# First attention of a two-layer decoder: four staging buffers for later pieces, the prefix product behind the projection, and 32-bit exponentials in an SBUF ring

### What does this kernel compute?

```python
x = _layernorm(x + _L0_attn_ref(x, w_attn, w_proj, adapter_wte, gating))   # the change is here
x = _layernorm(x + _L0_xattn_ref(x, ctx_4096, ...))   # fake-quantised x @ ctx
x = _layernorm(x + _L0_ffn_ref(x, W_base, ...))
x = _layernorm(x + _L1_attn_ref(x, Wq, Wkv, Wo))      # and two more blocks

def _L0_attn_ref(x, w_attn, w_proj, adapter_wte, gating):   # T 512, C 1024, 32 heads of 32
    qkv = einsum('btc,oc->bto', x, w_attn)
    q, k = _apply_rope(q, cos, sin), _apply_rope(k, cos, sin)
    attn = softmax(where(causal, q @ k.T / sqrt(hd), -inf))
    y = attn @ v
    # prefix: 10 adapter rows, projected by the same w_attn to ak, av
    ascores = gating[0] * softmax(q @ ak.T / sqrt(C))
    y = y + ascores @ av
    return einsum('btc,oc->bto', y, w_proj)
```

### What does the change do?

The pieces get four staging buffers in place of two: the two of before and the unused ends of the two tiles that hold the projection's split weights. Pieces 2 and 3, prepared in slots 18 to 22 before, now have the slots that pieces 4 and 5 had, and all later ones move back by one round of 16 slots, so that the last two fall in slots 124 to 128. A piece's load is issued 11 slots ahead of its use. TensorE does the prefix product behind its quarter of the projection instead of ahead of it. The 32-bit exponentials go to a ring of four tiles in SBUF (in memory that the second layer uses), so that new scores wait for the exponentials of the bank and no longer for the low half; ScalarE in turn waits for the low half before it writes a tile of the ring again. And ScalarE copies the first half of turned queries and keys behind a slot's exponentials and not ahead of them.

```diff
--- before.py
+++ after.py
@@ -127,11 +127,13 @@
         apT_h, apT_l = sb("apT_h", [P, 2, TT, P], F16), sb("apT_l", [P, 2, TT, P], F16)
         y, yz = sb("y", [P, 2, P], F32), sb("yz", [P, 2, P], F32)
         mask = yz[:, 0, :]
-
-        STAGING = 2
-        p_st = (m.xo[:, :], m.xoT[:, :, :].rearrange("p k t -> p (k t)"))
+        e32 = m.late[:, :].rearrange("p (u n) -> p u n", u=4)
+
+        STAGING, EARLY = 4, 2
+        spare = lambda a: a[:, :, :].rearrange("p k n -> p (k n)")[:, 2 * KT * QKV:].bitcast(F32)
+        p_st = (m.xo[:, :], m.xoT[:, :, :].rearrange("p k t -> p (k t)"), spare(m.wb_h), spare(m.wb_l))
         BASES = 3
-        b_st = (*p_st, r[:, :, :].rearrange("p t n -> p (t n)"))
+        b_st = (*p_st[0:2], r[:, :, :].rearrange("p t n -> p (t n)"))
         x_st = m.s1[:, 0:KT // 2, :].rearrange("p i (k t) -> p i k t", k=KT)
 
         const_in, q_in, x_in = sem("const_in"), sem("q_in"), sem("x_in")
@@ -191,15 +193,14 @@
 
 
         W_FIRST, W_AT = (8, 9, 10, 11), (1, 5, 7, 10)
-        LOADS = 4
+        LOADS = 11
         QUANT_AT = 10
 
         PIECES = 2 * KT
-        AT_FIRST = 4
-        PREP_AT = {12: ((0, 0), (0, 1)), 13: ((1, 0), (1, 1)), 18: ((2, 0),), 19: ((2, 1),), 21: ((3, 0),), 22: ((3, 1),)} | \
-            {ROUND * (1 + n // 2) + ((12, 13), (14, 16))[n % 2][h]: ((n + AT_FIRST, h),)
-             for n in range(PIECES - AT_FIRST) for h in range(2)}
-        LOAD_AT = {s + LOADS: n + STAGING for s, parts in PREP_AT.items() for n, h in parts if h and n + STAGING < PIECES}
+        PREP_AT = {12: ((0, 0), (0, 1)), 13: ((1, 0), (1, 1))} | \
+            {ROUND * (1 + n // 2) + ((12, 13), (14, 16))[n % 2][h]: ((n + EARLY, h),)
+             for n in range(PIECES - EARLY) for h in range(2)}
+        LOAD_AT = {s - LOADS: n for s, parts in PREP_AT.items() for n, h in parts if h == 0 and n >= EARLY}
 
 
 
@@ -249,8 +250,7 @@
                         .then_inc(turned[u % RING], 16)
 
                 def load_piece(n):
-                    if n >= STAGING:
-                        sp.wait_ge(p_done, 2 * (n - STAGING + 1))
+                    wait(sp, p_done, 2 * (n - STAGING + 1))
                     src = d["ctx_rows"][:, n, :] if n < KT else d["w_proj"][:, n - KT, :]
                     sp.dma_start(p_st[n % STAGING], src).then_inc(p_in[n % STAGING], 16)
 
@@ -278,7 +278,7 @@
                     sp.dma_start(dst[:, :], src.partition_broadcast(P)).then_inc(q_in, 16)
                 for n in range(4):
                     load_w(1, n)
-                for n in range(STAGING):
+                for n in range(EARLY):
                     load_piece(n)
                 for s in range(SLOTS):
                     if (u := unit(s, TURN)) is not None:
@@ -363,7 +363,7 @@
                         pe.wait_ge(qkt_lo, 2 * (g + 1))
                     if u == 0:
                         pe.wait_ge(masked, 2)
-                    wait(pe, exp_lo, u // 2 - 1)
+                    wait(pe, exp_done, u - 2)
                     for p in range(3):
                         for j in (u % G, u % G + 1):
                             rows = slice(j * HD, (j + 1) * HD)
@@ -432,7 +432,7 @@
                         pe.wait_ge(at_lo, NG)
                         pe.wait_ge(p_done, 2 * PIECES)
                     if n == 1 and k == 0:
-                        pe.wait_ge(exp_lo, UNITS // 2 - 1)
+                        pe.wait_ge(exp_done, UNITS - 2)
                     pe.wait_ge(yt_lo, TT * k + n + 1)
                     at = slice(ORDER[n] * P, (ORDER[n] + 1) * P)
                     for h in range(2):
@@ -460,10 +460,10 @@
                         scores(u)
                     if (u := unit(s, ATTEND)) is not None:
                         attend(u)
+                    if lg is not None:
+                        project(lg, s % ROUND // G, j * SHARE, (j + 1) * SHARE)
                     if j == 0 and (w := window(s, 2)) is not None:
                         prefix_attend(w)
-                    if lg is not None:
-                        project(lg, s % ROUND // G, j * SHARE, (j + 1) * SHARE)
                     if j == 0 and (w := window(s, 3)) is not None:
                         turn_y(w)
                     if lg is not None:
@@ -536,7 +536,8 @@
                 for s in range(SLOTS):
                     j, at, lg = s % G, s % ROUND, lg_of(s)
                     for part in qk_part(s - 1):
-                        qk_hi(*part)
+                        if part[1]:
+                            qk_hi(*part)
                     if (u := unit(s, EXP)) is not None:
                         n = key_len(u)
                         act.wait_ge(peaked, u // 2 + 1)
@@ -544,7 +545,11 @@
                             act.wait_ge(turned[u % RING], 16 * (u // RING))
                         shift = nmax[:, u % RING:u % RING + 1]
                         act.activation(probs[:, u % RING, 0:n], SC[u % 4][:, 0:n], ACT.Exp, bias=shift).then_inc(exp_hi, 1)
-                        act.activation(SC[u % 4][:, 0:n], SC[u % 4][:, 0:n], ACT.Exp, bias=shift).then_inc(exp_done, 1)
+                        wait(act, exp_lo, u // 2 - 1)
+                        act.activation(e32[:, u % 4, 0:n], SC[u % 4][:, 0:n], ACT.Exp, bias=shift).then_inc(exp_done, 1)
+                    for part in qk_part(s - 1):
+                        if part[1] == 0:
+                            qk_hi(*part)
                     for part in finished(s - 1):
                         evac(*part)
                     if (g := attending(s, PS_AT + 2)) is not None:
@@ -591,7 +596,7 @@
 
                     n, at = key_len(u), slice(u % RING, u % RING + 2)
                     dve.wait_ge(exp_done, u + 2)
-                    split_lo(dve, probs[:, at, n:2 * n], pair(u)[:, :, 0:n], 1.0, probs[:, at, 0:n]).then_inc(exp_lo, 1)
+                    split_lo(dve, probs[:, at, n:2 * n], e32[:, u % 4:u % 4 + 2, 0:n], 1.0, probs[:, at, 0:n]).then_inc(exp_lo, 1)
 
                 def normalise(w):
                     i, base = w % 2, 2 * w
@@ -1861,8 +1866,9 @@
         m.s1 = sb("s1", [P, KT, C], F32)
         parts = m.s1[:, :, :].rearrange("p k n -> p (k n)").bitcast(F16).rearrange("p (z k n) -> p z k n", z=2, k=KT)
         m.s1h, m.s1l = parts[:, 0], parts[:, 1]
-        m.kvw, m.kvT = sb("kvw", [P, KT, P], F32), sb("kvT", [P, T], F32)
-        m.rel, m.slopes = sb("rel", [P, T], F32), sb("slopes", [P, NH], F32)
+        m.late, m.slopes = sb("late", [P, KT * P + 2 * T], F32), sb("slopes", [P, NH], F32)
+        m.kvw = m.late[:, 0:KT * P].rearrange("p (k n) -> p k n", k=KT)
+        m.kvT, m.rel = m.late[:, KT * P:KT * P + T], m.late[:, KT * P + T:]
         with ExitStack() as layer0:
             sb0 = lambda n, s, t: layer0.enter_context(nc.sbuf_tensor(n, s, t))
             m.x = sb0("x", [P, TT, C], F32)
```

### What does the profiler show before the change?

The page is one execution under the profiler, slowest core; times in us unless marked ns, Lnnn a source line. Parts: engine busy times, 40 slices in busy tenths (PEclk is TensorE's granted clock), DMA queues, the critical chain, the costliest instruction groups (busy, mean ns, idle before and its releaser), DMA issues. The chain is left out here.

```text
span 593.3 us, 12932 instructions; the slowest of 8 cores (576.6 to 593.3 us)
## 1 busy us (share of the span) xinstructions
PE 514.3 (87%) x4919; PEld 319.3 (54%) x4926; DVE 426.6 (72%) x832; ACT 326.9 (55%) x686; POOL 249.8 (42%) x326
## 2 busy tenths in 40 slices
PE   3869799999999999987888999989968996898972
PEld 1444456566665556553434455555866774894430
DVE  3757768787878787868657788686448895875665
ACT  3558569686868686757425212331239992766120
POOL 2475667778787775220000021123427850405200
PEclk9998889999999999998899899999998998889977
DMA  8863977999898968967915070000299903449300
GB/s 210 260 170 92 201 172 154 162 189 182 155 196 149 207 106 152 205 136 152 165 53 156 0 284 2 1 0 1 68 359 301 316 25 127 186 187 202 83 0 36
DMA packets 101694, 86.08 MB, mean 145 GB/s; under 512 B 90240, under 2 KB 91776, under 8 KB 100096
## 3 DMA queue, kind: packets, MB, share of 16 engines
q1 hardware_dynamic: 98976, 72.28, 51.4%
q0 software_dynamic: 2464, 12.85, 8.6%
q10 hardware_dynamic: 192, 0.13, 0.1%
HBM read 66.10 MB, written 0.52 MB: 112 GB/s over the span
## 5 line engine op out<-in xcount | busy, mean ns | idle before, releaser
L325 PE MATMUL bank<-wb_h,xT 128*128 128x384 f16 x512 | 150.3, 339 | 11.5 <-DVE wb_l L76 9.6
L546 ACT ACTIVATE a_probs<-bank,a_nmax 128x128 f16<-128x128 f32 (+3 forms) x128 | 68.5, 535 | 37.3 <-DVE a_nmax L588 28.4
L325 PE MATMUL bank<-wb_l,xT 128*128 128x384 f16 x256 | 86.9, 339 | 0.0
L588 DVE TENSOR_REDUCE a_nmax<-bank 128x2 f32<-128x256 f32 (+3 forms) x64 | 52.5, 821 | 42.2 <-PE bank L374 41.8
L325 PEld LDWEIGHTS bank<-wb_h,xT 128*128 128x128 f16 x512 | 51.3, 100 | 43.0 <-DVE wb_l L76 11.6
L547 ACT ACTIVATE bank<-bank,a_nmax 128x128 f32<-128x128 f32 (+3 forms) x128 | 65.2, 509 | 0.0
L754 POOL TENSOR_TENSOR a_t<-a_qk,a_cos 128x256 f32<-128x256 f32 x32 | 25.6, 801 | 66.9 <-ACT a_qk L501 51.0
L76 DVE SCALAR_TENSOR_TENSOR a_probs<-bank,a_probs 128x256 f16<-128x256 f32 (+3 forms) x64 | 52.1, 815 | 0.6 <-ACT bank L547 0.6
L300 PE MATMUL bank<-a_v_h,a_probsT 128*128 128x33 f16 x320 | 37.9, 180 | 8.5 <-DMA a_probsT<-a_probs 7.3
L843 POOL TENSOR_TENSOR de_rstd<-de_ve,de_half 128x1 f32<-128x1 f32 x12 | 6.6, 552 | 86.8 <-DVE de_ve L824 86.8
L736 POOL TENSOR_TENSOR wb_l<-x,wb_h 128x768 f16<-128x768 f32 x24 | 39.8, 1657 | 2.0
(11 more groups left out here) (326 smaller groups left out, 1470.9 us busy)
## 6 DMA issues: line engine op xcount, KB each, us to landing
x<-in_w_attn POOLq DMA_DIRECT2D x24, 384.0 KB, 5.0
s<-in_w_q SPq DMA_DIRECT2D x1, 4096.0 KB, 14.1
l_s<-in_w_xq SPq DMA_DIRECT2D x4, 1024.0 KB, 10.3
l_s<-in_w_o SPq DMA_DIRECT2D x1, 4096.0 KB, 18.8
s<-in_w_xk SPq DMA_DIRECT2D x1, 4096.0 KB, 26.6
l_s<-in_ctxT SPq DMA_DIRECT2D x1, 4096.0 KB, 14.5
x<-in_w_attn SPq DMA_DIRECT2D x8, 384.0 KB, 7.4
l_s<-in_ctx_rows SPq DMA_DIRECT2D x1, 3072.0 KB, 9.8
```

What stands on the lines that cost most here:

```text
L325: mm = pe.matmul(LIN[i % 2][:, 0:QKV], m.xT[:, i, k, int(p == 2), :], (w_l if p == 1 else w_h)[:, lg % 2, k, :], start=(n == 0), stop=(n = ...
L546: act.activation(probs[:, u % RING, 0:n], SC[u % 4][:, 0:n], ACT.Exp, bias=shift).then_inc(exp_hi, 1)
L588: dve.tensor_reduce(nmax[:, u % RING:u % RING + 2], pair(u)[:, :, 0:key_len(u)], AX.X, ALU.max, negate=True).then_inc(peaked, 1)
```

### How long did it take before?

| | |
|---|---|
| time, median of 3 runs (588.72 to 593.52) | 588.73 us |
| profiled execution: its own time | 595.06 us |
| profiled execution: span of the slowest core | 593.3 us |
| spans of the eight cores | 576.6 to 593.3 us |
| TensorE (PE) busy | 514.3 us (87%) |
| VectorE (DVE) busy | 426.6 us (72%) |
| ScalarE (ACT) busy | 326.9 us (55%) |
| GpSimd (POOL) busy | 249.8 us (42%) |

### Did it help?

Change in run time: +1.7%.

| | before | after |
|---|---|---|
| time, median of 5 runs | 588.96 us (588.72 to 599.21) | 600.90 us (598.72 to 616.40) |
| ratio | | 1.0171, 95% interval 1.0119 to 1.0223 |
| profiled execution, span of the slowest core | 593.3 us | 599.1 us |
| spans of the eight cores, their median | 585.5 us | 592.2 us |
| VectorE busy | 426.6 us | 451.3 us |

The kernel became slower, by 7 to 13 us (the interval of the ratio times 589). In some executions of every kernel here the cores of a die run at a lower granted clock and take some per cent longer; the ratios leave these executions out, the medians and ranges do not. TensorE's busy time hardly changed (514.3 to 517.3 us); that of VectorE and GpSimd grew by 25 and 20 us, with the same number of instructions.

What follows compares the result with a forecast made beforehand. The prediction took TensorE as the limit of the attention stage; gains of 6.8 us (start), 2 us (middle) and 2 us (end) less 1 us gave 9.8 us, so 588.7 became 579 us, 8 in 10 between 573 and 586.

Steps and rivals of the forecast that it cites:

- exponentials written to SBUF should cost what they cost in the bank: Attention stage: writing the 32-bit exponentials to SBUF in place of a score bank adds no time; nothing in the sum.
- strongest way to a slower end: VectorE's some 60 low halves collide with GpSimd, a third of a microsecond each, half reaching TensorE: 590 to 595 us; chance 0.05.
- full 9.8 us of gains: Whole forecast gain, nearly all on TensorE's path in the attention stage: 6.8 + 2 + 2 - 1 us.
- TensorE is the limit: Attention stage, 90 to 240 us: TensorE's products and loads leave it almost no gaps.
- The gap near the start: Wait for piece 3 of the context rows goes: 4.2 us of TensorE's wait plus 2.6 us of lowered clock, 6.8 us.
- The middle: 95 to 240 us: TensorE's waits for prefix product (2.1 us) and score products (0.9 us) give at most 3.0, counted 2 us.
- The end of the stage: After the projections, scores waiting for the exponential alone let VectorE find its next scores ready; counted as 2 us.
- The 1 us taken back for the last two pieces: Last projecting round: the last two pieces now cost ScalarE and VectorE a few us of work there; 1 us subtracted.

### Why was the prediction wrong?

The forecast was 579 us, the measured time 600.9 us: slower by 1.7% (interval 1.2 to 2.2%) in place of faster by 1.7%. Inside the kernel a round is 16 slots of the schedule, in which one group of heads is projected; the last projection product comes at 251 us and the next stage starts at 339 us (medians over the cores, before).

**The main cause.** VectorE computes the low half of the probabilities from two operands, the 32-bit exponentials and their 16-bit half. Before, the first lay in a score bank and the second in SBUF; the change puts both in SBUF. From then on a low half that begins while an operation of GpSimd is reading SBUF is held until that operation ends, and GpSimd is held in the same way by a low half. The shown chain: with this place alone changed in the kernel before, the time was 1.0149 of before (1.0085 to 1.0214), the 1024-wide low half took 1.43 us in place of 1.21, and four rounds of the projection took 128.9 us in place of 120.8. With the exponentials put back into the score banks (place and waits) and the rest of the change kept, the loss was gone: 0.9884 of before (0.9833 to 0.9936). With 66 us of GpSimd's weight work replaced by 54 us of fills, which read nothing, the kernels with the exponentials in SBUF and in the banks came out alike: 1.0029 and 1.0031 of before. TensorE's waits for VectorE and GpSimd from 40 to 240 us follow: 8.1 to 11.0 us on the eight cores before, 15.8 to 17.5 in the changed kernel, 15.7 to 18.2 with the place alone changed, 7.8 to 9.0 with the exponentials back in the banks, 8.0 to 8.8 with fills.

The Trainium skill, page "SBUF — State Buffer", section "Who interferes with whom", states this rule: "A DVE instruction with two SBUF inputs contends with a GpSimd instruction that reads SBUF, not with one that only writes it: its second input comes through the shared read interface." (DVE is VectorE.) By that rule the low half is slowed by GpSimd's products and subtractions and not by fills, and the traces agree: in single cases 1.49 to 1.57 us where a product or a subtraction was running, 1.21 us (1024 wide) or 0.95 us (768 wide) beside fills or an idle GpSimd.

**The step that failed: "exponentials written to SBUF should cost what they cost in the bank".** The sum put the place of the exponentials at nothing. For the engine that writes them this nearly held (ScalarE 528 ns on average, 509 before). The step did not ask about the engine that reads them. VectorE's low halves took 67.4 us in place of 52.1, 0.24 us more each, VectorE as a whole 24.7 us more and GpSimd 19.9 us more. The prediction did name this collision as its strongest way to a slower end, with a third of a microsecond for each low half, and gave a slower end a chance of 0.05. The mechanism was right and the size near. The guess that half of it would reach TensorE was near too: with the place alone changed the low halves took 13.0 us more in all, and the four rounds 8.1 us more. But the time of 590 to 595 us that it gave for this case was too low as well, since it was set against the full 9.8 us of gains, and the chance was far too small. GpSimd was busy 108 of the 145 us from 95 to 240 us in the kernel before, 96 of them in products, scalings and subtractions that read SBUF, so a collision was the ordinary case there and not an accident.

**"TensorE is the limit".** The prediction read this from the steady part. That slower helpers would then cost little was not written down, but the sum goes by it. From 95 to 240 us TensorE was busy 139.1 us before and 131.4 us after, as its waits grew from 5.6 to 12.6 us, those for VectorE and GpSimd from 4.1 to 11.5 us. In a schedule of fixed slots, in which TensorE waits several times in each round for a short result of VectorE, helpers that were busy 79 and 75% of the time (VectorE 114.9 us, GpSimd 108.3 us of 145) had little to give before TensorE stood.

**The gap near the start, counted as 6.8 us: right in kind, too large.** Near 70 us ScalarE waited for the load of a piece of the context rows, TensorE stood 4.2 us behind it, and the granted clock was 0.56 and 0.75 after that; later pieces and earlier loads were to close this gap. The waits went, and the clock stayed at 1.00. Over the first two rounds this gave 3.8 us as a median over the cores (65.9 to 62.1 us). The 6.8 us were read on the slowest core, where TensorE's wait was 4.2 us; on the eight cores it was 1.5 to 4.2 us, with a median of 2.6. The slowest core owed most of its place to this gap: on it the third round began at 101.6 us, on the median core at 96.6, and at 93.1 us on the median core of the changed kernel. With the exponentials back in the banks the changed kernel gave 4.8 us over the first two rounds.

**The middle, counted as 2 us: nothing.** Two waits of TensorE for VectorE's low halves, of the turned prefix weights (2.1 us in 145) and of the probabilities (0.9 us), were to go by a later prefix product and by the new place of the exponentials. They disappeared by name and the first came back at the next instruction of TensorE: the projection then waited 3.3 us for the low half of the prefix weights. With the two changes of order undone the changed kernel took 1.0172 of before, the same as with them. In the changed kernel with the exponentials back in the banks, four rounds of the middle took 123.2 us, 2.4 us more than before, so that staging and orders gave nothing there.

**The end of the stage, counted as 2 us: nothing.** Here scores were no longer to wait for the low half. From the last projection product to the next stage's first product it took 87.6 us before and 87.5 us after, by the medians, and 87.6 us with the exponentials and the wait back in the banks. VectorE was the busier engine there (from 270 to 280 us 8.29 of 10 us before, 8.67 after, TensorE 7.37 and 7.01), so that VectorE's work and not its waiting set the pace is likely; no run tested it. The 1 us taken back for the last two pieces can't be told apart in these figures.

**What stays open.** The ratio of the changed kernel with its exponentials back in the banks says 1.2% below the kernel before. Its three runs behind that ratio took 591.5 to 593.7 us, though, and the kernel before had a median of 591.9 us in its fourteen, and the last projection product and the next stage's first product stood within 0.2 us of those before. So a gain from the rest of the change is not shown, and more runs would be needed to tell. The changed kernel with only 8 of 384 columns of GpSimd's weight work done stayed at 1.0115 of before although its low halves were shorter: TensorE's waits for VectorE and GpSimd from 40 to 240 us fell to 6.4 to 7.2 us, but those for transposing transfers rose from at most 2.7 to 3.1 to 13.6 us. Why the transfers came later was not tested.

### What carries over to other kernels?

When an operand moves from a bank to SBUF, look at the engine that reads it as well as the one that writes it. Count whether both inputs of a VectorE operation then lie in SBUF, and how long GpSimd reads SBUF in the same stretch. Where both hold, one input left in a bank keeps the two engines apart, and here that was worth more than giving the bank back early. Read a gap's worth on all cores and not on the slowest one alone, since that can be the one where the gap was longest, as here. And waits of TensorE of a few tenths of a microsecond gave nothing here when they were moved, as the next instruction needed a result of the same engine.

### What did the runs show that was not expected?

The collision works both ways, and the operation that begins later pays. Of the 128 low halves of 1024 columns in the changed kernel's traces of eight cores, 104 began while GpSimd had an operation running that reads SBUF; each grew from 1.21 us by what was left of that operation (0.17 to 0.67 us) less 0.13 us. With the exponentials back in the banks as many began beside GpSimd and lost nothing. A pair of rope products of GpSimd takes 0.87 us alone and took 1.85 us where it began with 1.13 us of a low half to go. So a short operation pays most: it can be held for longer than it takes itself.

Fills and low halves are free of each other: 277 fills beside low halves took 0.73 to 0.76 us each. Fills are not free of everything that VectorE does, though. With the exponentials in SBUF 24 of the 576 fills on the eight cores took 0.90 us, and these are the ones that began while VectorE ran a TENSOR_SCALAR from SBUF to SBUF.

VectorE's sum of two 128x128 tiles in SBUF, which the change leaves alone, had the collision before too: 317 ns on average before on the slowest core, with single ones up to 1.78 us on the eight cores, 433 ns after, and 292 ns in both kernels with fills.
